# Lead products three to a block, and chunks 0 and 1 folded some blocks sooner

**Profile.** One profiled execution on the slowest core, in us unless ns is written; L12 is line 12 of the kernel. 1 busy time (PEld: TensorE's weight loads), 2 busy tenths in 40 slices (PEclk: granted clock), 3 DMA queues, 4 the chain that ended last, 5 costly groups with the idle time before them and its releaser, 6 DMA issues.

```text
span 131.4 us, 2230 instructions; the slowest of 8 cores (130.8 to 131.4 us)
## 1 busy us (share of the span) xinstructions
PE 116.4 (89%) x732; PEld 64.8 (49%) x732; DVE 108.7 (83%) x185; ACT 82.5 (63%) x176; POOL 103.7 (79%) x77
## 2 busy tenths in 40 slices
PE   6779998899989899985599956999999999999990
PEld 6434854434454235422155324599698787434430
DVE  5119987799869999999999999998892289999942
ACT  3138484998865988999684694869991145450000
POOL 5899999989999999999999999999992026650000
PEclk9999999999999999999999999999999999999999
DMA  3999810568888663989731796000000000000004
GB/s 115 193 251 284 341 65 10 160 109 211 276 232 212 228 102 65 267 219 324 207 49 36 195 319 210 2 0 0 5 0 0 0 2 5 0 0 0 0 4 155
DMA packets 5775, 15.94 MB, mean 121 GB/s; under 512 B 586, under 2 KB 1514, under 8 KB 5124
## 3 DMA queue, kind: packets, MB, share of 16 engines
q1 hardware_dynamic: 5764, 15.80, 43.2%
HBM read 11.05 MB, written 0.56 MB: 88 GB/s over the span
## 4 chain that ended last, share of the span: by engine, by line
PE 57%; DVE 21%; issue 8%; ACT 7%; DMA 4%; SPq 1%; DVEq 1%; ACTq 0%
PE ps L1353 12%; PE ps L1303 11%; PE ps L1191 8%; DVE lead L945 7%; PE ps L1134 5%; PE ps L1249 4%; DMA home<-in_ctxT 4%; DVE home L965 4%; DVE ps L965 4%; PE ps L1209 3%; PE ps L1154 3%; ACT ps L780 3%; ACT ps L795 2%; DVE home L971 2%; PE ps L1220 2%
## 5 line engine op out<-in xcount | busy, mean ns | idle before, releaser
L1191 PE MATMUL ps<-diag_a,suffix 128*128 128x512 f32 x64 | 33.6, 626 | 2.7 <-DVE lead L945 1.9
L795 ACT ACTIVATE ps<-dd_own,home 128x255 f32<-128x255 f32 x64 | 27.9, 468 | 3.8 <-DVE home L965 2.1
L669 POOL TENSOR_TENSOR home<-dd_own,b_own 128x1024 f32<-128x1024 f32 x12 | 28.0, 2371 | 0.6 <-DMA dd_own<-dd 0.6
L965 DVE TENSOR_TENSOR_SCAN home<-ps,home 128x512 f32<-128x512 f32 x20 | 24.1, 1214 | 0.0
L677 POOL TENSOR_TENSOR home<-home,c_own 128x1024 f32<-128x1024 f32 x10 | 23.5, 2362 | 0.0
L780 ACT ACTIVATE ps<-ps 128x512 f32<-128x512 f32 x32 | 18.3, 574 | 8.2 <-PE ps L1191 8.2
L945 DVE TENSOR_TENSOR lead<-ps,du_t 128x512 f32<-128x512 f32 x32 | 21.4, 678 | 0.8 <-ACT ps L780 0.6
L1303 PE MATMUL ps<-x,w_down 128*128 128x256 f32 x72 | 17.8, 387 | 0.9 <-DVE lead L945 0.7
L1191 PEld LDWEIGHTS ps<-diag_a,suffix 128*128 128x128 f32 x64 | 10.1, 189 | 13.1 <-issue 12.4
L1353 PE MATMUL ps<-w_up,diag_a 128*128 128x512 f32 x36 | 16.0, 594 | 0.0
L1303 PEld LDWEIGHTS ps<-x,w_down 128*128 128x128 f32 x72 | 13.0, 190 | 3.6 <-issue 2.2
(11 more groups left out here) (139 smaller groups left out, 173.7 us busy)
## 6 DMA issues: line engine op xcount, KB each, us to landing
dd_own<-dd SPq DMA_DIRECT2D x16, 256.0 KB, 5.2
w_down<-in_down_w SPq DMA_DIRECT2D x2, 1152.0 KB, 10.7
home<-in_down_rows SPq DMA_DIRECT2D x1, 2048.0 KB, 8.7
w_up<-in_up_w SPq DMA_DIRECT2D x1, 1280.0 KB
z<-in_xz SPq DMA_DIRECT2D x1, 1024.0 KB, 11.1
w_up<-in_up_w SPq DMA_DIRECT2D x1, 1024.0 KB
home<-in_ctxT SPq DMA_DIRECT2D x2, 256.0 KB, 4.2
x<-in_xT SPq DMA_DIRECT2D x1, 512.0 KB, 8.0
```

Of the source, the lines that this page charges most:

```text
L669: nc.gpsimd.tensor_tensor(block_states(j).rearrange("p (s l) -> p s l", l=HALF), dd_own[:, j % DD_RING, 1, None, :].broadcast_to([P, OWN, ...
L795: nc.scalar.activation(decay_bank(h)[:, k * HALF + 1:(k + 1) * HALF], dd_own[:, j % DD_RING, 0, 1:HALF], ACT.Exp, scale=a_own[:, j, s:s + ...
L965: nc.vector.tensor_tensor_scan(to, decay_bank(h), half_states(h), 0.0, ALU.mult, ALU.add).then_inc(scanned, 1)
L1191: nc.tensor.matmul(ps[:, bank, :], suffix[:, c, t * P:(t + 1) * P], diag_a[:, c, g * GROUP:(g + 1) * GROUP, :].rearrange("p n e -> p (n e) ...
```

**Old kernel.**

| what | value |
|---|---|
| time before, median of 3 runs | 133.16 us (132.93 to 133.16) |
| profiled execution, its own time | 133.15 us |
| its span on the slowest core | 131.4 us (130.8 to 131.4 over the cores) |
| busy: TensorE, VectorE, GpSimd, ScalarE | 116.4, 108.7, 103.7, 82.5 us |
| scans (L965), 32 halves | 24.1 + 7.2 us, 1.22 us each with its latency |
| lead products (L945), 32 | 21.4 us, 678 ns each |
| down-projections (L1303), 72 matmul records | 17.8 us |
| first scan / last weigh on VectorE | starts at 39.42 us / ends at 99.26 us |
| last weigh on GpSimd | ends at 92.40 + 7.02 = 99.42 us |
| TensorE's granted clock | 0.998 to 1.0 of full on all cores |

**Task.**

```python
# cross "attention" is a selective state-space layer (two-part sequence of 512 tokens)
x = einsum('ed,bld->bel', in_proj_w, ctx); u = silu(causal_conv4(x) + conv_b)
dt_lo, Bm, Cm = split(einsum('ke,bel->bkl', x_proj_w, u))        # 16 + 16 + 16 rows
delta = softplus(dt_proj_w @ dt_lo + dt_proj_b); A = -exp(A_log)
state = state * exp(delta[t] * A) + (delta[t] * u[t]) * B[t]      # over t, 512 channels x 16 states
y[t]  = sum_n state[:, n] * C[t, n]
y = (y + D * u) * silu(z)                                        # z = layernorm(x)
x = x + tanh(g_xattn) * y
# then a mixture of 8 experts, top 2, and a shared one, with the second residual
h = gelu(layernorm(x) @ wd[e] + bd[e]) * combine[e]
x = x + tanh(g_ffn) * (sum_e h @ wu[e] + combine @ bu + shared)
```

**Patch.** Per block of scans three lead products until all 32 are done (before: 2, 3, 3 and then 2). Chunk 0 is gated at half 12 (before 18), chunk 1 at half 18 (23), chunk 2 at half 27 (29); GpSimd's and TensorE's lists follow. VectorE weighs block 11 too. The first pick makes only the start of block 0, and a second the rest of chunk 0's. Pick 2 moves one pair further down TensorE's list, pick 3 gets another bank, and the waits that guard the banks are changed to fit. The down-projections are reordered; seven instead of six of chunk 2's stand ahead of the last fold.

```diff
-WEIGHED_ON_DVE = (5, 8, 15)
+WEIGHED_ON_DVE = (5, 8, 11, 15)
...
-AHEAD = 11
-CATCH_UP = 3
+UNITS_PER_BLOCK = 3
-GATE_AT = {18: 0, 23: 1, 29: 2}
-AFTER_GATE_ON_ACT = {0: ("scan", 22), 1: ("scan", 27), 2: ("scan", 30)}
+GATE_AT = {12: 0, 18: 1, 27: 2}
+AFTER_GATE_ON_ACT = {0: ("scan", 17), 1: ("scan", 21), 2: ("scan", 29)}
-Z_AFTER_HALF = {5: "exp_z", 8: "log_z", 10: "sigmoid_z"}
+Z_AFTER_HALF = {3: "exp_z", 5: "log_z", 7: "sigmoid_z"}
-DOWN_BEFORE_FOLD = 5
-DOWN_BEFORE_STATES = 6
-SHARED_LATE = 2
+PICK_AT = {9: 1, 14: 2}
+DOWN_BEFORE_STATES = 7
...
 def units_until(j):
-    if j == 0:
-        return FIRST_UNITS
-    return min(len(LEADS), AHEAD + 2 * j - max(0, CATCH_UP - j))
+    return min(len(LEADS), FIRST_UNITS + UNITS_PER_BLOCK * j)
...
-        yield from (("multiply", i) for i in range(first, middle))
         if j == 0:
             yield "start", 0
             yield "clear", 2
+        yield from (("multiply", i) for i in range(first, middle))
...
     yield from outers(8, 9)
-    yield from weighs(2, 3)
+    yield from weighs(2, 4)
+    yield "gate", 0
     yield from outers(9, 10)
-    yield from weighs(3, 4)
+    yield from weighs(4, 5)
     yield from outers(10, 12)
-    yield from weighs(4, 6)
-    yield "gate", 0
-    yield from outers(12, 13)
-    yield from weighs(6, 7)
-    yield from outers(13, 14)
-    yield from weighs(7, 8)
+    yield from weighs(6, 8)
+    yield from outers(12, 14)
+    yield from weighs(9, 10)
     yield from outers(14, 16)
-    yield from weighs(8, 16)
+    yield from weighs(10, 16)
...
-        if (m - 2) % per_chunk == per_chunk - 1 and m > per_chunk + 1:
-            yield "pick", (m - 2) // per_chunk
+        if m in PICK_AT:
+            yield "pick", PICK_AT[m]
         if m == per_chunk:
             yield "sum", m - 1
             yield "du", 3
+            yield "pick_first", 0
+        yield "arg", 2 * m + 1
+        if m == per_chunk:
             yield "pick", 0
-        yield "arg", 2 * m + 1
-        if m != per_chunk:
+        else:
             yield "sum", m - 1
...
-    yield from (("down", (e, 0)) for e in (4, 5, 0, 1))
+    yield from (("down", (e, 0)) for e in (4, 5))
     yield "sum", pairs - 1
+    yield from (("down", (e, 0)) for e in range(4))
     yield "skip", 1
     yield "fold", 1
+    yield from (("down", (e, 0)) for e in (6, 7))
     yield "pick", NW - 1
-    yield from (("down", (e, 0)) for e in (2, 3))
-    yield from (("down", (e, 0)) for e in (6, 7))
-    yield "down", (NX, 0)
-    yield "tokens", 0
-    yield "squares", 0
-    yield from (("down", (e, 1)) for e in range(0, DOWN_BEFORE_FOLD))
-    yield "down", (NX, 1)
+    yield from (("down", (e, 1)) for e in range(0, 8))
+    for c in range(2):
+        yield "down", (NX, c)
+        yield "tokens", c
+        yield "squares", c
     yield "skip", 2
     yield "fold", 2
-    yield from (("down", (e, 1)) for e in range(DOWN_BEFORE_FOLD, 8))
-    yield "tokens", 1
-    yield "squares", 1
-    yield "skip", NW - 1
     yield from (("down", (e, 2)) for e in range(0, DOWN_BEFORE_STATES))
-    yield from (("down", (NX, c)) for c in range(2, SHARED_LATE))
     yield "tokens", 2
     yield "squares", 2
+    yield "skip", NW - 1
     yield "fold", NW - 1
-    yield "turn", 0
-    yield "turn", 1
-    yield "turn", 2
-    yield from (("down", (NX, c)) for c in range(SHARED_LATE, NW))
+    yield from (("turn", c) for c in range(NW - 1))
+    yield from (("down", (NX, c)) for c in range(2, NW))
     yield "tokens", 3
-    yield from (("down", (e, 2)) for e in range(DOWN_BEFORE_STATES, 6))
+    yield from (("down", (e, 2)) for e in range(DOWN_BEFORE_STATES, 8))
     yield "squares", 3
-    yield from (("down", (e, 2)) for e in range(6, 8))
     yield from (("down", (e, 3)) for e in range(0, 1))
     yield "spread", 0
...
-PICK_BANKS = (0, 4, 4, 0)
+PICK_BANKS = (0, 4, 4, 4)
...
             def evacuate_lead_sum(c):
                 if c >= 2:
-                    act.wait_ge(picked, c - 1)
+                    act.wait_ge(picked, c)
...
             def start_states(c, first, last):
-                dve.wait_ge(picked, c + 1)
+                dve.wait_ge(picked, 1 if (c, last) == (0, 1) else c + 2)
...
-            def pick_states(c):
+            def pick_states(c, first, last):
                 pe.wait_ge(lead_sum_ready, c + 1)
+                if (c, first) == (0, 1):
+                    pe.wait_ge(h0_ready, 1)
                 if c >= 1:
                     pe.wait_ge(h0_ready, started(c - 1))
-                for r in range(BLOCKS):
+                if c >= 2:
+                    pe.wait_ge(x2_ready, c - 1)
+                for r in range(first, last):
...
             def add_skip(c):
-                pe.wait_ge(h0_ready, started(NW - 2))
+                pe.wait_ge(h0_ready, started(min(c + 1, NW - 1)))
...
             def down(e, c):
-                    if DOWN_BANKS[e] == PICK_BANKS[-1]:
-                        pe.wait_ge(h0_ready, started(NW - 1))
+                    if DOWN_BANKS[e] == LEAD_SUM_BANK:
+                        pe.wait_ge(lead_sum_ready, NW)
...
                     if DOWN_BANKS[e] == TOKEN_BANK:
                         pe.wait_ge(scanned, TWO_FROM)
+                        pe.wait_ge(weighed_dve, halves_weighed(TWO_FROM))
```

More of the change, by code:

```diff
@@ L1314, in _ @@
                     sum_lead(k)
+                if what == "pick_first":
+                    pick_states(0, 0, 1)
                 if what == "pick":
-                    pick_states(k)
+                    pick_states(k, 1 if k == 0 else 0, BLOCKS)
                 if what == "fold":
```

**After the run.** The edit cost 11.9% of the run time.

The changed kernel takes 148.91 us, median of 4 runs (148.31 to 150.86), against 133.16 us (132.93 to 133.21): a ratio of 1.119, 95% interval 1.114 to 1.124. It is 15.75 us slower, and its cores, which had all agreed within 0.6 us, now lie between 140.7 and 146.8 us.

What follows compares the result with a forecast made beforehand. VectorE's last weigh was to bound the last fold: 99.26 - 0.75 (sooner start) + 1.9 (block 11) + 0.9 (pick 2) = 101.3 us, 0.6 us later than before; forecast 133.5 us, 80% range 132.4 to 134.4 us.

Steps and rivals of the forecast that it cites:

- TensorE's reserve is taken away and the last fold will wait for VectorE: At chunk 3's fold: TensorE starts it at 100.71 us before, VectorE about 1.4 us behind; afterwards VectorE's sum counts.
- TensorE's work is done well before 100 us: On TensorE ahead of the last fold: lead products end two to three blocks sooner, so its work finishes well before 100 us.
- Pick 2 behind gate 0 (VectorE's gating of chunk 0) costs 0.9 us: On TensorE ahead of argument 29: pick 1.05, argument about 0.55, exponential 0.6 us against one 1.13 us scan; VectorE waits 0.9 us.
- The sooner products only change places on VectorE: In VectorE's list: lead products made sooner only change places; no time was added for them.
- Weighing block 11 costs 1.9 us: On VectorE: a weighed half takes 2.09 us, an only scanned one 1.13 us; weighing block 11 adds 1.9 us.
- The first start 0.75 us sooner: At the first start: the first pick alone takes about a quarter of 1.05 us; start about 0.75 us sooner than 39.22 us.
- The moved down-projection brings nothing, as the spread waits for VectorE: Ahead of the last fold: the down-projection moved there gains nothing, since the spread of the mean afterwards waits for VectorE anyway.
- 101.3 us: End of VectorE's last weigh, where the last fold starts: 99.26 - 0.75 + 1.9 + 0.9 us, 0.6 us later than before.
- the waits of 0.19 us for ScalarE: Late in VectorE's scans: if these waits shrink, the last fold starts a bit sooner than 101.3 us.

**Why the prediction was wrong.**

**The main cause.** The change made the kernel 15.75 us slower (133.16 to 148.91 us). More than half of that is TensorE running at 1.2 GHz behind waits that the new order made. With TensorE kept at work in these waits by extra matmuls, and nothing moved in any list, the kernel took 140.37 us: 8.5 us came back. The clock cost at least that, since on three of eight cores it still fell at the last fold: of two cores that started that fold at the same time, the one that lost its clock took 138.9 us, the other 137.1 us. The remaining 7.2 us (against 133.16 us) are these 1.8 us and the waits and the work that the new lists put on VectorE. The two causes are not independent: moving pick 2, the small matmuls on TensorE that regroup chunk 2's start states, one pair later, without any extra work, won 6.3 us, as it takes away a wait and the fall of the clock behind it.

**How it runs.** On the slowest core of the changed kernel TensorE stood idle for 1.31 us ahead of pick 1, for 2.34 us ahead of pick 2 and for 2.70 us ahead of the shared expert's first down-projection. It ran at 0.50 of its clock from 74 to 80 us and at 0.53 from 97 to 108 us. Fold 2 (the sum of chunk 2 over its states) took 3.64 us instead of 1.93, VectorE waited 3.76 us for it at gate 2, and the last fold began at 114.2 instead of 100.7 us. The Trainium skill, "TensorE: Matmul & The Clock Gate", Part 1, says that the clock is halved by default and that activity releases it. On the activity the trace agrees: in the changed kernel 1.2 GHz came only behind idle time of TensorE, and the clock was back at 0.98 or more of full on all cores once the longest gaps were filled. A start at half clock is not seen in it: the granted clock is 1.00 in the first 2 us already.

Point by point, as the prediction put it:

- *TensorE's reserve is taken away and the last fold will wait for VectorE.* Right: in the changed kernel that fold is released by VectorE's last weigh, with 0.42 us of idle time ahead of it.
- *TensorE's work is done well before 100 us.* This is the step that failed. It counted TensorE's work and took for granted that it runs at the rates of the kernel before; the clock had no term. What TensorE had to do ahead of the last fold ended at 113.8 us on the slowest core, and at 104.9 us on a core that kept its clock with the waits filled, since part of it stands behind gate 2. Of the four engines only TensorE became slower at the same work: its argument matmuls took 673 instead of 626 ns a record in the mean, while VectorE's scans (1213 and 1214 ns), ScalarE's decays (467 and 468) and GpSimd's inputs (2352 and 2371) stayed.
- *Pick 2 behind gate 0 (VectorE's gating of chunk 0) costs 0.9 us.* The mechanism was right, the size not: VectorE waited 1.65 us at full clock and 3.41 us at half. The sum took 0.55 us for the argument behind the pick, which is one of its two records; an argument takes 1.10 us, and with that the prediction's own terms give 1.05 + 1.10 + 0.6 - 1.13 = 1.6 us.
- *The sooner products only change places on VectorE.* Wrong. They bring waits of 1.51 and 0.42 us behind pick 1, of 0.68 us behind the first start and of 1.01 us behind fold 0, 3.6 us together at full clock. At pick 1 the argument matmul that TensorE needed for the next product stood behind the pick, and that behind ScalarE's copy of the sums, which came after the moved exponential of z (1.05 us). None of these waits was undone by itself, so this link is argued and not shown.
- *Weighing block 11 costs 1.9 us.* It was in the sum rightly for VectorE, but not its second effect: the shared expert's token bank is the decay bank that it reads, and TensorE waits 2.70 us for it. With that weighing alone given back to GpSimd the two shortest runs still took 147.2 and 147.5 us: TensorE's wait fell to 1.12 us, but fold 2 then waited 3.65 us for GpSimd, and took 3.64 us.
- *GpSimd* was left out of the sum. Its list had no gap before; now weighings whose scans aren't there yet stand ahead of the next inputs (waits of 1.04 and 2.92 us for VectorE's scans on core 1), and the start of chunk 3 waits 1.02 us for its last input.
- *The first start 0.75 us sooner.* Right: over the eight cores it came at 37.6 to 38.4 us instead of 38.5 to 39.2 us, about 0.8 us sooner. Most of that was given back at once, by the 0.68 us wait for the next but one product.
- *The moved down-projection brings nothing, as the spread waits for VectorE.* The spread does wait for VectorE now, by 0.55 us; the down-projection was not moved by itself, so that it brings nothing is not shown.

The sum at full clock, on the core that took 136.5 us with TensorE's waits filled: the last weigh ended at 105.25 us, where the prediction had 101.3 us. VectorE's waits come to 0.68 + 1.51 + 0.42 + 1.01 + 1.65 + 1.02 + 0.19 = 6.5 us, where the prediction's sum held 0.9 us from the kernel before and 0.9 us for pick 2, 1.8 us in all. That is 4.7 us more. This core's first start came at 37.49 us, about 1 us sooner than reckoned (39.22 - 0.75 = 38.47 us, for the core that started last), and 4.7 less 1.0 us leave 3.7 of the 4.0 us by which the weigh was late. So even with the clock held the weigh came 4 us later than predicted, and most of that is the 3.6 us of waits that the sooner products brought, with 1.0 us for GpSimd's last input and 0.75 us more than reckoned at pick 2; of the waits of 0.19 us for ScalarE one is left, as the prediction half expected.

**What to carry to other kernels.**

An order that ends TensorE's work sooner can also open gaps in it, and such a gap can have a second price. Ahead of counting what a reordering wins, list where TensorE will stand idle for a microsecond or two, what it has to do right behind, and who waits for that, and price that work at 1.2 GHz as well, as the far end of the range: some gaps of this length left the clock alone (see below). A small matmul that waits for another engine's late result (a pick behind a gate) should stand behind the matmuls that are ready; one place in the list was worth 6.3 us here. When a profile shows more busy time for the same instructions, read the granted clock first, and fill the waits with harmless matmuls to see how much of a loss is the clock's. Fill no more than the wait: eight products too many held the last fold for 3 us here.

**What the runs showed of the hardware.**

The same gap does not cost each core the same. Of the eight cores of the profiled run of the changed kernel, all with gaps of 1.3 and 2.3 us in the same places, four lost clock after both, two only after the first, one only after the second and one (core 1) after neither; all eight did after the 2.7 us one. On the cores 1 and 2, with the same gaps, this made 140.8 and 146.8 us, and the slowest core counts.

The length of a gap does not decide it either. In the kernel before, TensorE stood idle for 1.58 us ahead of a sum on all eight cores, longer than the 1.31 us ahead of pick 1 behind which six cores of the changed kernel lost clock, and all eight kept 1.00:

```profile
61.23 0.64 PE L1209 MATMUL ps<-lead,b_t 128*32 128x128 f32 x16 [1.58 <-DVE lead L945]
```

With pick 2 one pair later a gap of 1.51 us, again ahead of a sum, left all eight cores at 1.00 from 68 to 90 us. In the kernel with the waits filled up to the last fold, TensorE was idle for 1.82, 0.76 and 0.42 us on its way there, at work in between, and that fold took 2.81 to 3.55 us on three cores and 1.93 us on five. What differs is the work around the gaps: a pick stood right behind the 1.31 us, a sum and arguments behind the 1.58 us. No run here shows whether that decides, or what makes one core lose its clock where another keeps it.
